# The layer normalisations' factor by logarithm and exponential on ScalarE, with one table set

## The diff under test

ScalarE takes the logarithm of variance plus eps and then, behind a wait on its own semaphore, the exponential of minus half of that, into the tile that held the reciprocal. The reciprocal on VectorE is gone; in its place the counter of VectorE's steps is passed on. VectorE's wait for ScalarE moves from the reciprocal to the operation that reads the factor. One table set is loaded ahead of ScalarE's program, and no other. Three unused semaphores go.

```diff
         def node_act(act, i, u, on):
             if on(2) or on(7):
                 act.wait_ge(dve_node, step_at(i, 0))
-                root(mv[:, (u - 1) % 2, before(on), :, 1], rs[:, before(on)], act_root)
+                root(act, mv[:, (u - 1) % 2, before(on), :, 1], rs[:, before(on)], ri[:, (u - 7) % 4, before(on)], act_root)
...
-        def root(variance, r, done):
-
-            nc.scalar.activation(r, variance, ACT.Sqrt, bias=eps_s[:, 0:1]).then_inc(done, 1)
+        logs = [0]
+
+        def root(act, variance, log, inverse, done):
+
+            logs[0] += 1
+            nc.scalar.activation(log, variance, ACT.Ln, bias=eps_s[:, 0:1]).then_inc(act_log, 1)
+            act.wait_ge(act_log, logs[0])
+            nc.scalar.activation(inverse, log, ACT.Exp, scale=-0.5).then_inc(done, 1)
...
         def node_inv(dve, i, u, on):
             at = step_at(i, 0)
-            if had_sums(on):
-                dve.wait_ge(act_root, count(0, i - 2))
-                nc.vector.reciprocal(ri[:, (u - 7) % 4, before(on)], rs[:, before(on)]).then_inc(dve_node, 1)
-            elif has_sums(on):
+            if had_sums(on) or has_sums(on):
                 passed(dve, dve_node, at + 2)
...  # node_norm
                 dve.wait_ge(dve_node, at + 3)
+                dve.wait_ge(act_root, count(0, i - 2))
...
-        def edge_inv(dve, s, k, i, u, on, chain, at, roots):
-            if on(s + 1):
-                dve.wait_ge(edge_root, count(roots, i - s - 1))
-                nc.vector.reciprocal(eri[:, (u - s - 1) % 2], ers[:, :]).then_inc(chain, 1)
-            elif on(s):
+        def edge_inv(dve, s, k, i, u, on, chain, at):
+            if on(s + 1) or on(s):
                 passed(dve, chain, at + k)
...
-        def edge_minus_mean(dve, s, k, i, u, on, chain, at):
+        def edge_minus_mean(dve, s, k, i, u, on, chain, at, roots):
             r = (u - s - 1) % 2
             if on(s + 1):
                 dve.wait_ge(chain, at + k + 1)
+                dve.wait_ge(edge_root, count(roots, i - s - 1))
                 minus_mean(ebias[:, r], emv[:, r], eri[:, r]).then_inc(chain, 1)
...  # ScalarE, ahead of its first stage
+            nc.scalar.preload_act_table_set("natural_log_exp_and_others")
             act.wait_ge(consts_ready, 1)
...  # ScalarE, src_step (dst_step and out_step alike)
                     act.wait_ge(s_v[0], (i - 1) * 5)
-                    root(emv[:, u % 2, :, 1], ers[:, :], edge_root)
+                    root(act, emv[:, u % 2, :, 1], ers[:, :], eri[:, u % 2], edge_root)
...  # VectorE, src_step
                     dve.wait_ge(chain, at + 1)
+                    dve.wait_ge(edge_root, count(0, t))
```

More of the change, by code:

```diff
@@ L652, in gnn_program @@
         relu_ready = sem("relu_ready")
-        bi_in = [sem(f"bi_in{k}") for k in range(4)]
+        bi_in = [sem(f"bi_in{k}") for k in range(1)]
         soft_pe, soft_act, soft_dve, lanes_in = (sem(n) for n in ("soft_pe", "soft_act", "soft_dve", "lanes_in"))
@@ L657, in gnn_program @@
         s_wt = sem("s_wt")
+        act_log = sem("act_log")
         s_lb, pool_biased = sem("s_lb"), sem("pool_biased")
@@ L1496, in dst_step @@
                     act.wait_ge(t_v[2], (i - 4) * 5)
-                    root(emv[:, (u - 5) % 2, :, 1], ers[:, :], edge_root)
+                    root(act, emv[:, (u - 5) % 2, :, 1], ers[:, :], eri[:, (u - 5) % 2], edge_root)
                 node_act(act, *node)
@@ L1720, in src_step @@
                     link_rows()
-                edge_inv(dve, 1, 0, i, u, on, chain, at, 0)
+                edge_inv(dve, 1, 0, i, u, on, chain, at)
                 if on(2):
@@ L1787, in dst_step @@
                     dve.wait_ge(edge_ready, count(0, i - 7))
-                edge_inv(dve, 4, 1, i, u, on, chain, at, NT)
+                edge_inv(dve, 4, 1, i, u, on, chain, at)
                 add_carry(2)
@@ L1793, in dst_step @@
                 node_norm(dve, *node)
-                edge_minus_mean(dve, 4, 1, i, u, on, chain, at)
+                edge_minus_mean(dve, 4, 1, i, u, on, chain, at, NT)
                 node_means(dve, *node)
@@ L1851, in out_step @@
                     dve.wait_ge(edge_ready, count(NT, i - 7))
-                edge_inv(dve, 4, 0, i, u, on, chain, at, 2 * NT)
+                edge_inv(dve, 4, 0, i, u, on, chain, at)
                 node_sums(dve, *node)
@@ L1857, in out_step @@
                 node_norm(dve, *node)
-                edge_minus_mean(dve, 4, 0, i, u, on, chain, at)
+                edge_minus_mean(dve, 4, 0, i, u, on, chain, at, 2 * NT)
                 node_means(dve, *node)
```

## What the kernel has to compute

```python
def _layernorm(x, axis=-1, eps=1e-05):
    m = jnp.mean(x, axis=axis, keepdims=True)
    v = jnp.var(x, axis=axis, keepdims=True)
    return (x - m) / jnp.sqrt(v + eps)

# block 1, _L0_gnn_ref: one message layer
m = jnp.concatenate([h[src], w], axis=1)
tmp = jax.nn.relu(m @ W1.T + b1)
h_N = jax.ops.segment_sum(tmp, dst, num_segments=N_NODES)
h_total = jnp.concatenate([h, h_N], axis=1)
return jax.nn.relu(h_total @ W2.T)

# block 2, _transformer_conv, three times, relu between
logits = jnp.sum(q[dst] * k[src], axis=-1) * (1.0 / jnp.sqrt(d))
...                                       # softmax of the logits over each dst
agg = jax.ops.segment_sum(alpha[:, None] * v[src], dst, num_segments=n)
return agg + skip

x = _layernorm(x + _L0_gnn_ref(x, ...), axis=-1)
x = _layernorm(x + _L1_gnn_ref(x, ...), axis=-1)
```

## Baseline

| | |
|---|---|
| Time, median of 3 | 2302.01 us (2300.29 to 2304.13) |
| Profiled execution: its own time, its span | 2307.06 us, 2305.2 us |
| TensorE busy (mean granted clock 0.974 of full) | 2071.8 us, 90% |
| VectorE busy | 2027.2 us, 88% |
| ScalarE busy | 1682.1 us, 73% |
| GpSimd busy | 1379.5 us, 60% |
| Table loads on ScalarE: before roots, before the softmax's exponentials, at the first copy | 21, 20, 1; 1.283 us each |
| First normalisation of source rows applied (L1729) | 62.5 to 494.1 us |
| Roots of edge tiles (L510, `ers`), all stages | 61.9 to 2277.0 us, 147 of them |
| Roots of node tiles (L510, `rs`) | 33.8 us on, 201 of them |

### Its profile

The page is one execution under the profiler, slowest core; times in us unless marked ns, Lnnn a source line. Parts: engine busy times, 40 slices in busy tenths (PEclk is TensorE's granted clock), DMA queues, the critical chain, the costliest instruction groups (busy, mean ns, idle before and its releaser), DMA issues. The chain is left out here.

```text
span 2305.2 us, 52402 instructions
## 1 busy us (share of the span) xinstructions
PE 2071.8 (90%) x14246; PEld 1645.6 (71%) x14246; DVE 2027.2 (88%) x9892; ACT 1682.1 (73%) x3960; POOL 1379.5 (60%) x1415
## 2 busy tenths in 40 slices
PE   5899999999999999988988998999998989779993
PEld 4688888887878787766766576666676767677773
DVE  6799998989999999998888698877899988999994
ACT  2688888888788888866656775556766765788885
POOL 3577777740777777266774276771365653177646
PEclk8999999999999999999999999999999998999997
DMA  7787777765666666456987566886555544666542
GB/s 118 137 230 220 208 221 211 225 201 156 179 186 191 183 191 175 122 162 177 254 235 216 160 180 198 242 241 196 157 172 157 167 144 140 154 209 197 181 150 93
DMA packets 563729, 422.72 MB, mean 183 GB/s; under 512 B 82500, under 2 KB 490608, under 8 KB 563439
## 3 DMA queue, kind: packets, MB, share of 16 engines
q1 hardware_dynamic: 519103, 330.32, 49.7%
q0 software_dynamic: 43904, 88.44, 14.7%
q10 hardware_dynamic: 432, 0.60, 0.1%
HBM read 225.97 MB, written 194.74 MB: 183 GB/s over the span
## 5 line engine op out<-in xcount | busy, mean ns | idle before, releaser
L1012 POOL DMA_INDIRECT er<-u,slot_rows x588 | 566.6, 964 | 435.5 <-issue 308.7
L484 ACT ACTIVATE ob<-zb,fbias,ri 128x128 f32<-128x128 f32 x784 | 320.9, 483 | 4.3 <-DVE ri L559 2.9
L1121 POOL DMA_INDIRECT out_rows<-hT,logit_c x196 | 197.3, 1007 | 159.2 <-issue 158.5
L1025 POOL DMA_INDIRECT found_rows<-table_d,chunk_i x196 | 185.2, 945 | 154.0 <-DVE chunk_i L1653 59.0
L1012 POOL DMA_INDIRECT er<-in_x,src_all x196 | 189.1, 965 | 103.5 <-issue 46.2
L764 DVE SCALAR_TENSOR_TENSOR g1T<-bseg,g1T,bank 128x128 f32<-128x128 uint8 x567 | 196.3, 346 | 46.0 <-PE bank L1369 22.1
L578 DVE TENSOR_SCALAR x<-yb,mv,ri 128x128 f32<-128x128 f32 x784 | 236.7, 370 | 0.0
L1012 POOL DMA_INDIRECT er<-in_x,dst_all x196 | 195.1, 995 | 63.6 <-issue 46.1
L450 ACT ACTIVATE xT<-bank 128x512 f32<-128x512 f32 x196 | 116.3, 593 | 152.4 <-PE bank L382 151.3
L398 PEld LDWEIGHTS bank<-ws_s,h2T 128*128 128x128 f32 x1568 | 208.1, 195 | 7.3
L411 PE MATMUL bank<-w2a_s,xT 128*128 128x128 f32 x1568 | 211.2, 279 | 0.3 <-DVE ri L559 0.3
(11 more groups left out here) (252 smaller groups left out, 5593.8 us busy)
## 6 DMA issues: line engine op xcount, KB each, us to landing
xr<-in_x SPq DMA_DIRECT2D x196, 256.0 KB
u<-e SPq DMA_DIRECT2D x196, 256.0 KB, 3.4
out_rows<-ob SPq DMA_DIRECT2D x196, 256.0 KB
hs_d<-er SPq DMA_DIRECT2D x147, 256.0 KB
u<-r SPq DMA_DIRECT2D x98, 256.0 KB
hr<-hs_d SPq DMA_DIRECT2D x98, 256.0 KB
bseg<-seg_d SPq DMA_DIRECT2D x147, 128.0 KB
msg_d<-mrow SPq DMA_DIRECT2D x49, 256.0 KB
```

What stands on the lines that cost most here:

```text
L484: op = nc.scalar.activation(ob[:, k, j, :], zb[:, u % 4, j, :], ACT.Identity, scale=ri[:, u % 4, 0, j:j + 1], bias=fbias[:, u % 4, j:j + 1])
L1012: gp.indirect_dma_start(er[:, t % 4, j, 0:D], None, rows, bass.IndirectOffsetOnAxis(ids[:, t * J + j:t * J + j + 1], 0)).then_inc(done[t % ...
L1025: gp.indirect_dma_start(found_rows[:, k, j, :], None, table_d, bass.IndirectOffsetOnAxis(chunk_i[:, PAIR * r + j:PAIR * r + j + 1], 0)).th ...
L1121: gp.indirect_dma_start(out, bass.IndirectOffsetOnAxis(scat_all[:, t * J + j:t * J + j + 1], 0), hT[:, t * T + j * P:t * T + (j + 1) * P], ...
```

## On the chip

New time over old: 1.0055, so slower.

The kernel became slower: 2316.08 us median (2308.96 to 2319.82, 5 runs) against 2300.29 us (2297.79 to 2304.13, 5 runs) of the kernel before, a ratio of 1.0055 (95% interval 1.0038 to 1.0072; the quotient of the two medians, 1.0069, lies inside it). The forecast was 2291 us, in a range of 2270 to 2314 us, and faster.

A forecast was written before the change was run, and what follows sets the result against it. No single engine: TensorE in the source stage, VectorE nearest the limit in the destination stage. Gains of 7 us (destination), 5 us (layers, final rows) and 3 us (table loads), less 4 us, make 11 us: 2291 us, range 2270 to 2314.

The forecast's parts named there:

- No single engine sets the end: Source stage: TensorE without idle time, 200.00 of 200 us; destination stage: VectorE nearest the limit, 194.20, TensorE close at 187.47.
- 60.5 us come off VectorE: Whole kernel: 348 reciprocals, 38.2 and 22.3 us, leave VectorE; part of each overlaps neighbours, and a passed-on counter stays.
- The destination stage gains 7 us: Destination stage: some 14 us of reciprocals go; about half, 7 us, should show, since TensorE is close behind VectorE.
- The source stage gains nothing: Source stage: about 17 us of the reciprocals lie there and are worth nothing behind TensorE.
- The longer chain from variance to factor gives back 4 us: At the normalisations: the longer chain from variance to factor takes 4 us off the gains.
- the 102 forecast: ScalarE, at each root: a second activation of 290 ns or so, about 102 us in all.
- VectorE's wait for ScalarE's roots, 11.4 us, mostly goes: VectorE's wait for the roots, 5.4 and 6.0 us, mostly goes, since it moves behind the sums.
- The way to a slower kernel: Edge stages: ScalarE gets some 60 us more work; if a third makes TensorE wait, 2314 us; chance of slower 0.26.
- 3 us of the table loads show: Attention layers, softmax's chain: of 53 us of table loads that ScalarE loses, 3 us should show.
- 5 us in the layers and the final rows: Layers and final rows: the remaining 30 us of reciprocals meet an engine often waiting itself; 5 us should show.

The follow-up runs named there:

- e1T: Not a run but a buffer: ScalarE's edge copy from bank, 128x512, writes it; the last such copy marks the source stage's end in the traces.

## Afterwards

### Why the prediction was wrong

Two costs made the kernel slower, and the gains that should have paid for them were 5 us and, as far as could be measured, nothing. As parts of 2305 us: a second activation with its wait on ScalarE, added to the kernel before and nothing else, cost 0.67%, 15 us. Passing VectorE's counter on in the reciprocal's place (VectorE waits for its own last operation, then raises the counter) cost 0.55%, 13 us (a kernel without reciprocals, with and without the passing: 1.0034 and 0.9979 of the kernel before). The reciprocals' removal gave 0.21%, 5 us, once the passing was left out. The table loads' removal gave 0.04%, with an interval that holds zero.

These parts sum to 15 + 13 - 5 - 1 = 22 us where 13 to 18 were measured. The intervals, some 4 us or more on each large term, leave room for that, but the second activation also cost less in other surroundings: with the reciprocals gone and no passing, the time was 0.9979 of the kernel before with one activation and 1.0016 with two and one table set, 0.37% or 9 us more. The passing added 0.39 to 0.61% to that, 9 to 14 us. That ScalarE's lateness and VectorE's partly cover each other would fit; it is not shown.

- **No single engine sets the end: right.** Work added to ScalarE alone and waits added to VectorE alone each made the kernel slower.
- **60.5 us come off VectorE: wrong, and the first step that failed.** The prediction said that part of each reciprocal overlaps its neighbours and that a passed-on counter stays, but put no price on either. A reciprocal's row has 150 to 190 ns; between two edge operations of the destination stage it delayed the next by only 0.09 us (0.69 us from start to start, 0.60 with nothing between), and a node's and an edge's reciprocal together, in 35 of 44 steps, by 0.16 us (0.76 us). The passing delays it by 0.21 us (0.81 us): it waits until the operation ahead has ended, whereas without such a wait the next one starts about 0.08 us before that end. In a node step of the third layer the sums wait for the end of `yb` in any case, and the reciprocal cost nothing: 0.71 us from `yb` to the sums with it and without it, 0.81 to 0.83 with the passing. So what stood in the reciprocals' place held VectorE up longer than they had.
- **The destination stage gains 7 us: right for the reciprocals, but not got.** Without reciprocals and without the passing the stage took 474.1 us in place of 481.5, 7.4 us less. With the passing it took 482.1, and in the changed kernel 483.2 us. So the passing cost 8.0 us in this stage, of the order of 0.21 us in each of its 49 steps, 10 us by estimate.
- **The source stage gains nothing: right, but it lost.** TensorE had no idle time there, and with the second activations it did 2761 matmuls in 380 us in place of 2801; the stage ended 3.5 and 6.1 us later in two traces. With one activation and the passing it is back at 2799; with two and no passing it stays at 2763. So the loss in this stage is the second activation's.
- **The longer chain from variance to factor gives back 4 us: mis-sized, the second step that failed.** With its wait the second activation cost 9 to 15 us, though its rows took 72 us and not the 102 forecast, with 11 us of idle time before them. ScalarE issues in order, is 85% busy in the source stage, and the copies that TensorE waits for stand behind the root. From the root to the next operation it took 0.18 us, and with the second activation 0.44 us:

```profile
306.07 0.29 ACT L510 ACTIVATE ers<-emv,eps_s 128x4 f32<-128x4 f32 x1
306.25 0.58 ACT L1455 ACTIVATE e1T<-bank 128x512 f32<-128x512 f32 x1
```

```profile
307.37 0.29 ACT L513 ACTIVATE ers<-emv,eps_s 128x4 f32<-128x4 f32 x1
307.69 0.21 ACT L515 ACTIVATE eri<-ers 128x4 f32<-128x4 f32 x1
307.81 0.58 ACT L1458 ACTIVATE e1T<-bank 128x512 f32<-128x512 f32 x1
```

  That is 0.26 us twice in most steps, once for edges and once for nodes, where ScalarE's most frequent waits for TensorE, at three places of a step, had been at most 0.3 to 0.5 us long; two of the three nearly vanished, and TensorE waited 2.8 us for a copy. The later factor shows as well. Where the source rows are normalised, VectorE waited 10.2 us from 100 to 480 us, in 8 of 42 steps, and went on 0.1 us after the exponential's end each time (the profile names ScalarE for one of the 8 only); before, it waited 4.0 us there, at the reciprocal. First VectorE's wait before, then the two after (us in total, times, longest):

```profile
DVE eri L595 <- ACT ers L510: 4.0, 8, 0.5
```

```profile
DVE e L1733 <- issue: 8.9, 7, 1.5
...
DVE e L1733 <- ACT eri L515: 1.3, 1, 1.3
```

  No run separates ScalarE's fuller queue from the later factor.
- **VectorE's wait for ScalarE's roots, 11.4 us, mostly goes: wrong for the source rows.** Where it moved behind the sums, 2.4 us of it are left. In the source rows nothing stands between the old place and the new one, and there it grew, as said above, so that about 13 us are left in all.
- **The way to a slower kernel: in part right, its number partly luck.** The prediction's sentence for the other side had ScalarE's extra work in the edge stages make TensorE wait for 20 us, and gave 2314 us. The second activation did cost time there, but in the changed kernel's two traces these stages lost 5 and 8 us; the number came near 2316 us with the passing's cost left out and with gains elsewhere that were not seen.
- **3 us of the table loads show: not seen.** All 41 later loads, 53 us of ScalarE, taken out of the kernel before: 2303.98 against 2305.24 us, 0.9996 (0.9985 to 1.0007). A gain of 3 us lies just inside that interval, so it is not excluded. The Trainium skill (ScalarE: Activation LUTs, "What ACT_TABLE_LOAD costs") gives about 1283 ns to a load; the trace agrees, 1283 ns each.
- **5 us in the layers and the final rows: not seen.** From layer 0 to the end nine of the ten traces take 1322 to 1328 us, whatever the kernel, and two traces of the changed kernel alone differ by 6 us. The tenth, with two activations and no wait between them, took 1333.5 us. A gain of 5 us could not be told from this spread.

What stays open: by the ratios the changed kernel loses 13 to 18 us, by the medians 16, of which its traces place 5 to 8 us in the two edge stages. Where the rest lies in the later stages cannot be read from single traces.

### What to carry to other kernels

An instruction's row is not what its removal gives back: read the starts of its neighbours with and without it, and price what stands in its place; a wait of an engine for its own last operation with a raised counter behind it, 0.2 us here, can cost more than a small operation that hid behind it. Where an operation goes but its count must stay, let a neighbour raise the counter by two. Before moving work to an engine that issues in order, look at how long it waits at each place of a step, not at its busy share: here ScalarE was 15% idle in the source stage, but in pieces of at most 0.3 to 0.5 us at the places where it waited for TensorE most often, and two more small activations per step made the kernel slower.

### What the runs showed of the hardware that was not expected

- Two operations of VectorE with no wait between them overlap: the second starts 0.08 us before the first's end (`ey` for 0.68 us, next start after 0.60). A wait for the first and a raised counter between them made that 0.81 us. A wait alone, for a counter that the first operation raises itself, cost less: 0.71 us from `yb`, which took 0.67 to 0.68, to the sums. The Trainium skill (VectorE: DVE Perf Modes, "The DRAIN you can't avoid") tells of eight copies in a row that took as long with a semaphore after each as with one after the last. A wait for the engine's own counter with a separate raise behind it did cost time in this case, 0.21 us, and the measurement decides.
- The exponential with an immediate scale and no bias tile took 205 to 209 ns on a 128x4 or 128x8 tile, the logarithm with a bias tile 291 to 297 ns, as the root did.
